# Routed experts in two halves of the tokens, with the second half's gather moved into the next stage

### What is the reference?

```python
x = x + layernorm(L0_ffn(layernorm(x), ...))

def _L0_ffn_ref(x, Wg, bg, W1, b1, W2, b2):      # D, H, E = 128, 512, 8
    top1 = jnp.argmax(x @ Wg + bg, axis=-1)
    onehot = jax.nn.one_hot(top1, E, dtype=x.dtype)
    h = jax.nn.relu(jnp.einsum('btd,edh->beth', x, W1) + b1[None, :, None, :])
    y = jnp.einsum('beth,ehd->betd', h, W2) + b2[None, :, None, :]
    return jnp.einsum('betd,bte->btd', y, onehot)
```

### What was edited?

Every step of the routing is done twice, on 16 tiles each. Each half has its own sorted buffer of 16 + 7 = 23 blocks, so 46 blocks run in all. The first half is scattered ahead of the blocks. GpSimd issues the second half's 16 scatters one behind each of the first 16 blocks' staging copies, and the first half's 16 gathers one behind each of blocks 25 to 40's. TensorE turns the first half's results back, four tiles at a time, behind blocks 31, 35, 39 and 43. The second half's 16 gathers and additions are in the next stage, beside the preparation of its first unit. The eight diagonal tiles for the second bias are now made by GpSimd.

```diff
-        NBK = TB + E - 1
+        TH = TB // 2
+        HB = TH + E - 1
+        NBK = 2 * HB
...
+        FETCH_AT = HB + 2
+        BACK_AT = [FETCH_AT + 4 * k + 6 for k in range(TH // 4)]
...
             def _(sp):
-                sp.wait_ge(ms["scattered"], 16 * TB)
+                sp.wait_ge(ms["scattered0"], 16 * TH)
                 for i in range(6):
                     load(i)
                 for i in range(NBK):
+                    if i + 6 == HB:
+                        sp.wait_ge(ms["scattered1"], 16 * TH)
...
             def _(pe):
                 for t in range(2):
...
-                pe.wait_ge(ms["x_tok"], 2 * C)
-                pe.wait_ge(ms["tri"], 1)
-                pe.wait_ge(ms["hot"], 1)
-                nc.tensor.matmul(CNT_PS, ONES[:, 0:P], HOT, start=True, stop=True).then_inc(ms["counts"], 1)
-                nc.tensor.matmul(PRE_PS, TRI, HOT, start=True, stop=True).then_inc(ms["counts"], 1)
...
+                    pe.wait_ge(ms["x_tok"], (t + 1) * C)
+                    pe.wait_ge(ms["tri"], 1)
+                    pe.wait_ge(ms["hot"], t + 1)
+                    nc.tensor.matmul(CNT_PS, ONES, HOT[t], start=True, stop=True).then_inc(ms["counts"], 1)
+                    nc.tensor.matmul(PRE_PS, TRI, HOT[t], start=True, stop=True).then_inc(ms["counts"], 1)
+                    if t == 0:
+                        pe.wait_ge(ms["route"], 7)
+                        for e in range(E):
+                            pe.wait_ge(ms["diag"], e + 1)
+                            nc.tensor.matmul(BIAS_PS[:, e * D:(e + 1) * D], ONES, DIAG[e], start=True,
+                                             stop=True).then_inc(ms["bias_ps"], 1)
...
+                def back(k):
+                    pe.wait_ge(fetched[k], 64)
+                    if k >= 2:
+                        pe.wait_ge(ms["added"], k - 1)
+                    else:
+                        pe.wait_ge(ms["route"], ROUTE + 7)
+                    for j in range(4):
+                        mm = nc.tensor.transpose(ps[:, 6 + k % 2, j * P:(j + 1) * P], Y_TOK[:, 4 * k + j, :], w["ident"][:, :])
+                    mm.then_inc(ms["back"], 1)
...
+                    if i in BACK_AT:
+                        back(BACK_AT.index(i))
...
             def _(dve):
                 for t in range(2):
                     norm_dve(dve, ln, t * C + 1, M_NRM[t], tiles=m_tiles)
...
+                    choose(t)
+                    route(t)
...
             def _(pool):
...
+                for j in range(TH):
+                    scatter(0, j)
                 pool.wait_ge(ms["bias"], 2)
                 for i in range(NBK):
+                    if i % HB == 0:
+                        pool.wait_ge(ms["owner"], i // HB + 1)
                     e = pool.value_load(OWNER_I[0:1, i:i + 1], min_val=0, max_val=E - 1)
                     if i >= 3:
                         pool.wait_ge(ms["y_sb"], i - 2)
...
+                    if i == 0:
+                        pool.wait_ge(ms["x_tok"], 2 * C)
+                        pool.wait_ge(ms["pos"], 2)
+                    if i < TH:
+                        scatter(1, i)
+                    if FETCH_AT <= i < FETCH_AT + TH:
+                        fetch(i - FETCH_AT)
...
+        Y_AT = ["3a", "6a", "9a", "11b"]
...
+                def y_back(k):
+                    pe.wait_ge(y_in[k], 64)
+                    if k:
+                        pe.wait_ge(cs["y_added"], k)
+                    for j in range(4):
+                        mm = nc.tensor.transpose(M0[:, j * P:(j + 1) * P], Y_TOK[:, TH + 4 * k + j, :], w["ident"][:, :])
+                    mm.then_inc(cs["y_back"], 1)
...
                 for at in SLOTS:
                     pre(0, at)
+                    if at in Y_AT:
+                        y_back(Y_AT.index(at))
...
                 for k in range(1, DS):
                     pre(0, k)
+                    if k == 1:
+                        for j in range(TH):
+                            pool.indirect_dma_start(
+                                out=Y_TOK[:, TH + j, :], out_offset=None, in_=scratch_ys[1][:, :],
+                                in_offset=bass.IndirectOffsetOnAxis(ap=POS_I[1][:, j:j + 1], axis=0)).then_inc(y_in[j // 4], 16)
```

More of the change, by code:

```diff
@@ L71, in build @@
     scratch_k = nc.dram_tensor("scratch_k", [B * H, HR, S], BF16).ap()
-    ROWS = B * S + (E - 1) * P
-    scratch_xs, scratch_ys = (nc.dram_tensor(name, [ROWS, D], F32).ap() for name in ("scratch_xs", "scratch_ys"))
+    ROWS = B * S // 2 + (E - 1) * P
+    scratch_xs, scratch_ys = ([nc.dram_tensor(f"{name}{h}", [ROWS, D], F32).ap() for h in range(2)]
+                              for name in ("scratch_xs", "scratch_ys"))
     scratch_c = nc.dram_tensor("scratch_c", [2 * B, DS, CH], F32).ap()
@@ L677, in _ @@
                             n = min(8, (ROWS - at) // P)
-                            dst = scratch_xs[at:at + n * P, :].rearrange("(p r) d -> p (r d)", p=P)
-                            sp.dma_start(dst, ZEROS[:, 0:n * D]).then_inc(s_w2, 16)
-                        sp.wait_ge(s_w2, 16 * (len(loads) + (ROWS + 8 * P - 1) // (8 * P)))
+                            for rows in scratch_xs:
+                                dst = rows[at:at + n * P, :].rearrange("(p r) d -> p (r d)", p=P)
+                                sp.dma_start(dst, ZEROS[:, 0:n * D]).then_inc(s_w2, 16)
+                        sp.wait_ge(s_w2, 16 * (len(loads) + 2 * ((ROWS + 8 * P - 1) // (8 * P))))
                     for q in range(NO):
@@ L1096, in build, with by_half @@
         Y_TOK = h0[:, :].rearrange("p (j d) -> p j d", j=TB)
[L1097 to L1100, removed]
-        TRI_D = cols_at(11, P)
[L1102 to L1105, removed]
+        def by_half(slot, n, at=0):
+            return [cols_at(slot, n, at + h * n) for h in range(2)]
+        LOGIT, LESS, CAND, R_PRE = (by_half(8, TH * E, i * TB * E) for i in range(4))
+        HOT, R_INC, R_T = (by_half(9, TH * E, i * TB * E) for i in range(3))
+        ONES = cols_at(9, TH * E, 3 * TB * E)
+        IOTA_E, TRI, IOTA_B, IOTA_K = cols_at(10, TH * E), cols_at(10, P, 256), cols_at(10, TH, 384), cols_at(10, HB, 416)
+        CMP_B, CMP_K = cols_at(10, E * TH, 512), cols_at(10, E * HB, 512 + E * TH)
+        TRI_D = cols_at(11, P)
+        GMAX, GMIN, POS = (by_half(11, TH, 128 + 40 * i) for i in range(3))
+        POS_I = [small[:, 1, 32 + TH * h:32 + TH * (h + 1)].bitcast(I32) for h in range(2)]
+        N_E, NB_E, END_E, BASE_E = (by_half(11, E, 328 + 40 * i) for i in range(4))
+        OWNER, OWNER_I = by_half(11, HB, 488), cols_at(11, NBK, 536).bitcast(I32)
+        DIAG = [cols_at(17, P, P * e) for e in range(E)]
         BIAS = cols_at(12, E * (D + M)).rearrange("p (e n) -> p e n", e=E)
@@ L1119, in build @@
         T_PS, H_PS, Y_PS = ([ps[:, k + i, :] for i in range(2)] for k in (0, 2, 4))
-        PRE_PS, CNT_PS = ps[:, 6, 0:TB * E], ps[:, 7, 0:TB * E]
+        PRE_PS, CNT_PS = ps[:, 6, 0:TH * E], ps[:, 7, 0:TH * E]
         BIAS_PS = ps[:, 6:8, :].rearrange("p a n -> p (a n)")
@@ L1125, in build @@
             "consts", "tri", "gates", "turned", "x_tok", "logit", "g_max", "g_less", "g_cand", "g_min", "hot", "counts", "count",
-            "route", "pos", "owner", "scattered", "diag", "bias_ps", "bias", "staged", "block_t", "xt", "hidden", "relu",
+            "route", "pos", "owner", "scattered0", "scattered1", "diag", "bias_ps", "bias", "staged", "block_t", "xt", "hidden", "relu",
             "out", "y_sb", "stat", "mv", "log", "rstd", "y_norm", "back", "added")}
@@ L1129, in build @@
         y_out = [sem(f"m_y_out{i}") for i in range(4)]
-        fetched = [sem(f"m_fetched{i}") for i in range(TB // 4)]
+        fetched = [sem(f"m_fetched{i}") for i in range(TH // 4)]
+        ROUTE = 14
+        FETCH_AT = HB + 2
+        BACK_AT = [FETCH_AT + 4 * k + 6 for k in range(TH // 4)]
         with nc.Block() as block:
@@ L1137, in load @@
                         sp.wait_ge(ms["block_t"], i - NX_B + 1)
-                    sp.dma_start(XB[i % NX_B], scratch_xs[i * P:(i + 1) * P, :]).then_inc(xb_in[i % NX_B], 16)
-                sp.wait_ge(ms["scattered"], 16 * TB)
+                    sp.dma_start(XB[i % NX_B], scratch_xs[i // HB][i % HB * P:(i % HB + 1) * P, :]).then_inc(xb_in[i % NX_B], 16)
+                sp.wait_ge(ms["scattered0"], 16 * TH)
                 for i in range(6):
@@ L1146, in _ @@
                     sp.wait_ge(ms["y_norm"], i + 1)
-                    sp.dma_start(scratch_ys[i * P:(i + 1) * P, :], YB[i % 4]).then_inc(y_out[i % 4], 16)
+                    sp.dma_start(scratch_ys[i // HB][i % HB * P:(i % HB + 1) * P, :], YB[i % 4]).then_inc(y_out[i % 4], 16)
+                for k in range(4):
+                    sp.wait_ge(y_out[k], 16 * ((NBK - k + 3) // 4))
             @block.tensor
@@ L1157, in banks_free @@
                             pe.wait_ge(ms["logit"], (t - 1) * C + c + 1)
+                            if c == C - 1:
```

(126 more changed lines are left out.)

23 lines of the change are left out of this document (removed).

### What did one profiled run look like?

The page is one execution under the profiler, slowest core; times in us unless marked ns, Lnnn a source line. Parts: engine busy times, 40 slices in busy tenths (PEclk is TensorE's granted clock), DMA queues, the critical chain, the costliest instruction groups (busy, mean ns, idle before and its releaser), DMA issues. The chain is left out here.

```text
span 2625.9 us, 37919 instructions
## 1 busy us (share of the span) xinstructions
PE 2101.3 (80%) x13707; PEld 813.3 (31%) x13707; DVE 1852.9 (71%) x2994; ACT 1490.5 (57%) x2123; POOL 657.1 (25%) x889
## 2 busy tenths in 40 slices
PE   4489999986989748477878878873899999999975
PEld 2133333332434438123323333320222222222212
DVE  3478888872646325168777787864899999999943
ACT  4326666665455426155455544532577777777774
POOL 0100000000000064457776677752000000000000
PEclk8669999998999869689888888885899999999996
DMA  4531111113000012111222222212010101010003
GB/s 122 155 115 61 48 45 61 48 32 115 0 0 0 0 53 63 29 57 61 77 75 62 65 78 75 81 56 71 7 44 25 43 25 43 26 42 27 28 25 87
DMA packets 126770, 139.63 MB, mean 53 GB/s; under 512 B 31160, under 2 KB 88344, under 8 KB 126240
## 3 DMA queue, kind: packets, MB, share of 16 engines
q1 hardware_dynamic: 124544, 133.10, 16.9%
q0 software_dynamic: 2048, 4.20, 0.5%
HBM read 82.81 MB, written 52.82 MB: 52 GB/s over the span
## 5 line engine op out<-in xcount | busy, mean ns | idle before, releaser
L607 DVE TENSOR_REDUCE m_cat<-ps 128x1 f32<-128x512 f32 (+3 forms) x1824 | 1041.5, 628 | 123.8 <-PE ps L486 72.9
L580 ACT ACTIVATE work<-ps 128x1024 f32<-128x1024 f32 (+3 forms) x896 | 785.5, 932 | 384.8 <-PE ps L516 223.4
L486 PE MATMUL ps<-work 50*128 50x512 bf16 (+3 forms) x1792 | 509.3, 376 | 142.3 <-DMA work<-scratch_q 61.6
L547 PE MATMUL ps<-work 128*32 128x512 f32 (+3 forms) x3584 | 439.5, 562 | 0.8 <-ACT work L580 0.5
L1926 POOL TENSOR_TENSOR work<-work 128x512 f32<-128x512 f32 x256 | 326.2, 1280 | 97.2 <-DVE work L1823 93.0
L486 PEld LDWEIGHTS ps<-work 50*128 50x128 bf16 x1792 | 134.0, 93 | 676.7 <-DVE m_cat L607 520.3
L516 PE MATMUL ps<-work 53*128 53x512 bf16 (+3 forms) x1792 | 283.3, 359 | 21.6 <-ACT work L580 14.0
L1573 PE MATMUL ps<-work,w_ident 128*128 128x512 f32 x512 | 275.8, 666 | 1.5 <-DVE w_W L1830 1.0
L1703 ACT ACTIVATE ps<-work,a_neg 128x512 f32<-128x512 f32 x256 | 174.5, 687 | 131.0 <-DVE work L1823 130.6
L628 POOL CAST m_parts<-m_neg 40x128 bf16<-40x128 f32 x48 | 13.7, 285 | 884.2 <-DVE m_neg L619 884.2
L1811 DVE TENSOR_TENSOR work<-work,ps 128x1024 f32<-128x1024 f32 x128 | 154.0, 1203 | 47.2 <-PE ps L1565 38.9
(11 more groups left out here) (298 smaller groups left out, 2494.3 us busy)
## 6 DMA issues: line engine op xcount, KB each, us to landing
work<-scratch_c SPq DMA_DIRECT2D x128, 256.0 KB, 3.2
scratch_o<-work SPq DMA_DIRECT2D x64, 256.0 KB, 2.2
work<-scratch_k SPq DMA_DIRECT2D x128, 100.0 KB
work<-scratch_q SPq DMA_DIRECT2D x128, 100.0 KB
scratch_q<-work SPq DMA_DIRECT2D x48, 128.0 KB, 2.4
scratch_k<-work SPq DMA_DIRECT2D x48, 128.0 KB, 2.4
scratch_q<-w_W SPq DMA_DIRECT2D x48, 128.0 KB, 2.8
scratch_k<-w_W SPq DMA_DIRECT2D x48, 128.0 KB, 2.7
```

Source lines behind the costliest of these rows:

```text
L486: mm = nc.tensor.matmul(dst2[par][:, 0:width], q_cols(p, 2 * pr + par, qt * P, P)[rows, :], KP[p][rows, pr, half * CH:half * CH + width], ...
L547: mm = nc.tensor.matmul(OB[32 * j:32 * j + 32, off:CH], VP[p][:, kc, j, :], src, start=(kc == 0), stop=(kc == lastk[qh]))
L580: nc.scalar.activation(EB[slot_at[n]][pr][:, :, off:CH], SB[pr][:, :, off:CH], ACT.Exp, scale=SCALE).then_inc(sems["exp_done"], 1)
L607: nc.vector.tensor_reduce(dst, SA[bank_at(gi, i, par) % 3][:, 0:width], AX.X, ALU.max).then_inc(sems["scores1_read"], 1)
```

### What were the times without the change?

| what | value |
|---|---|
| median of 3 runs | 2627.17 us (2618.97 to 2627.64) |
| the profiled execution, its own time | 2627.72 us |
| its span in the profile | 2625.9 us |
| TensorE busy, share of the span | 80% |
| VectorE busy | 71% |
| ScalarE busy | 57% |
| GpSimd busy | 25% |

### What was predicted before the run?

GpSimd's indirect DMA issue was taken to bound scatters and gathers, and GpSimd to pace the 32 shared blocks. Terms -35 - 41 + 36 + 6 = -34 us gave 2593 us, 2575 to 2610 in 8 of 10 cases.

### Did it help?

Run time went down by 2.2%.

The changed kernel takes 2566.16 us (median of 4 runs, 2565.09 to 2568.0) against 2626.18 us (4 runs, 2618.97 to 2627.64). The ratio is 0.9776, 95% interval 0.9757 to 0.9795: 60 us faster, where 34 us were forecast. The profiled execution took 2566.42 us with a span of 2564.6 us.

A forecast was written before the change was run, and what follows sets the result against it.

The forecast's parts named there:

- Front: Expert stage ahead of the blocks: first scatter at about 903 us, first load about 925 against 960.2, 35 us earlier.
- Blocks: Expert stage's 46 blocks: 32 with an indirect DMA at about 2.4 us each, about 107 us against 71, 36 us lost.
- First gather: Among the blocks, at the first half's first gather: a stall of some 3 us, counted in the blocks' 107 us.
- Back: End of the expert stage: the 41 us from the last store to the last gather leave the path.
- Next stage: Stage after the experts: TensorE waits for the first four gathers and turns all ahead of its matmuls, some 6 us lost.
- Behind the change: From the first scan to the end: a change of 0 us was forecast.
- The rival: Beside the blocks: an indirect DMA costs GpSimd about 2.3 us instead of 1.27, for about 2627 us; slower given 0.02.

### Why was the prediction wrong?

The main cause of the gain is that indirect DMA was taken off the path and put where GpSimd waited anyway, in three places: the second half's 16 scatters beside the first 16 blocks, the first half's 16 gathers beside blocks 25 to 40, and the second half's 16 gathers in the next stage. With these three placements undone together and the halves kept, the kernel took 2610.6 us instead of 2566.2, so they carry 44.4 us of the gain; the halves alone were worth 13.6 us against the kernel before in the same series. The prediction had this mechanism and the direction right. It failed on sizes, and forecast 34 us for a gain of 60; the largest miss is its price of a block that shares GpSimd with an indirect DMA, 2.4 us where 2.0 to 2.2 were measured.

- Front: the first block was to start 35 us earlier, since half the scatters are ahead of it and they begin while the second half is still being normed. Counted from the stage's start, the first store comes 34.9 us earlier. This held. With the second half's scatters put back ahead of the blocks, the first store came 16.3 us later and the kernel took 17.5 us more, so about half of it is this placement; the rest is the halves'.
- Blocks: this is the step that failed most. The blocks were to take 107 us against 71, at 2.4 us for each that has an indirect DMA. They took 95.6. The sum added the DMA's back-to-back distance of 1.27 us to 0.91 us of copies and then more for waits and register loads. But that distance holds 0.30 us in which GpSimd only issues, and between copies it is 0.16 us. So a block with a scatter took 2.01 us, 0.98 + 0.62 + 0.30 and small gaps, against 1.89 us without a DMA, and a block with a gather 2.17 us on average. For 32 shared blocks, half of each kind, that makes 67 us instead of the 77 in the sum. That GpSimd would set the pace was right for the blocks with a scatter, where it was never idle for longer than 0.17 us.
- First gather: a stall of about 3 us was forecast for the wait until the first half is stored. It was larger: GpSimd waited 5.4 us, and one distance between stores was 8.79 us, 6.9 more than in the kernel that has this gather behind the last block. TensorE stood idle for 4.84 us and then ran at a granted clock of 0.50, its lower level of 1.2 GHz, so that eight matmuls took 2.08 us instead of 1.06. Of TensorE, the Trainium skill's "TensorE: Matmul & The Clock Gate" (section "What's actually happening") says that throttled is the default state and activity releases it; the trace agrees here, with 1.00 before the idle time and 0.50 behind it. With this gather put behind the last block the loop took 84.8 us, 10.8 us less, and the kernel only 5.1 us more: this placement is the least useful of the three.
- Back: 41 us were counted from the last store to the last gather, and the tail behind it was put at no change. It did change: from the last gather's start, its landing, the transposes, the addition and the barrier took 7.5 us (1091.5 - 1084.0), and what now stands behind the last store takes 2.9 us in all. The stretch shrank by 45.7 us.
- Next stage: its preparation was to lose 6 us to TensorE's waits and transposes. With the second gather left out it took 41.0 us, with it 42.7: the cost is 1.7 us. Against the kernel before the stretch grew by only 0.6 us, 42.1 to 42.7. The chain there is full of waits for ScalarE, and three of the four groups of transposes found their data landed and fell into those. With this gather put back into the expert stage the kernel took 26.3 us more, the most of the three placements.
- Behind the change: nothing was forecast, and 8.0 us were gone there. Of these, 3.1 us in the last stage are not the change's: the unchanged kernel, profiled again, took 66.2 us there instead of 69.5. The other 4.7 us in the scan stage are 674.0 us in both profiles of the kernel before and at most 669.9 us in six profiles with halves; TensorE's granted clock is 0.86 against 0.87 over it. TensorE's idle time ahead of the stage is not the reason: the kernel with the halves kept and all three placements undone has it too, 40.5 us behind the last store, and took 669.9. Whether these 4.7 us go with the change, and what sets them, stays open.

By terms, the forecast was off by 11 us in the blocks, 4.7 at the back, 5.4 in the next stage and 8.0 behind it, less 1.8 us by which the stage began later, in these two executions; together 27 us, the distance of 61.3 from 34.

The rival did not come about: an indirect DMA beside the blocks was to cost GpSimd about 2.3 us, by the copies, its waits and VectorE's use of the same memory. A scatter there took 0.98 us and 0.16 us of issue ahead of it, against 0.96 and 0.30 us where the scatters follow one another. The Trainium skill's "SBUF — State Buffer" (section "SBUF: two separate sides") tells of a trap in which VectorE, in one of its two-port modes, holds the port pair that it shares with GpSimd, and the descriptors of a DMA issued there can't be written. The traces do not show it here: in the kernel with the first half's gathers put behind the last block, VectorE's normalising instruction ran beside a gather's issue, and neither was longer than alone (0.35 and 0.95 us). What did get longer is that instruction beside GpSimd's copies, as the last section shows.

### What carries over to other kernels?

An engine that waits in each turn of a pipeline is the place for its own serial work: 16 scatters that took 20 us alone cost the loop 1.4 us, because GpSimd had 1.04 us of waiting in each block and the scatter takes 1.14. Price such an insertion by what the engine really runs, without the issue gaps of a back-to-back series, and only the excess over the pipeline's pace counts. Don't put a wait for the pipeline's own output into the engine that feeds it: the first gather's wait of 5.4 us emptied the pipeline, and with the same gathers placed behind the loop the kernel took only 5.1 us more.

### What was not expected of the hardware?

VectorE's normalising instruction got longer in the blocks that have a scatter, by GpSimd's copies and not by the indirect DMA. The line's view in the changed kernel, with scatters (938 to 960 us) and then without (964 to 978 us); durations are least, median and most ns:

```profile
L1388 DVE TENSOR_SCALAR work<-work x12: 524/695/781, 938.3 to 960.2; 128x128 f32<-128x128 f32 x12
```

```profile
L1388 DVE TENSOR_SCALAR work<-work x8: 398/400/403, 964.2 to 977.7; 128x128 f32<-128x128 f32 x8
```

The median is 695 against 400 ns, for the same shape. In the changed kernel's blocks the instruction never lies beside the issue of an indirect DMA. Where it is long it starts soon after one of GpSimd's copies and ends about 0.1 us behind the end of a copy; with no copy beside it, it takes 0.33 to 0.35 us. One row from a block with a scatter, one from the kernel before, where no indirect DMA runs at that time, and one from the kernel with the first gather behind the last block, beside a gather's issue:

```profile
948.11 0.62 POOL L1425 COPY work<-w_W 128x512 f32 x1
948.18 0.64 DVE L1388 TENSOR_SCALAR work<-work 128x128 f32<-128x128 f32 x1
```

```profile
1034.30 0.61 POOL L1379 COPY work<-w_W 128x512 f32 x1 [1.33 <-DVE work L1341]
1034.30 0.69 DVE L1354 TENSOR_SCALAR work<-work 128x128 f32<-128x128 f32 x1
```

```profile
1018.75 0.95 POOL L1411 DMA_INDIRECT h<-scratch_ys,small  x1 [0.30 <-issue]
1018.80 0.35 DVE L1388 TENSOR_SCALAR work<-work 128x128 f32<-128x128 f32 x1
```

So the scatter lengthens VectorE's instruction by moving the copies: without one, the copy starts 0.29 us ahead of the instruction, which then meets its second half alone. It cost little, as VectorE had slack in each block; in a loop that VectorE bounds it would show.
